# First edge loop of a two-layer graph network: one set of VectorE operations per group on second-stage outputs laid over two PSUM banks

### What does this kernel compute?

```python
a   = leaky_relu((m1_s @ W_alpha).reshape(e, 4, 16))
a   = sum(a * alpha_dot, axis=-1)                  # logits, 4 heads
ex  = exp(a - segment_max(a, dst)[dst])
alpha = ex / segment_sum(ex, dst)[dst]
...
val_s, val_v = gated(m1_s @ Ws_val, m1_v @ Wv_val)
m2_s, m2_v = _cg_tp(val_s, val_v, y0, y1, w2_...)  # products with y0, y1
hs = m2_s @ Ws_vlin                                # 64 values
hv = einsum('ecx,cd->edx', m2_v, Wv_vlin)          # 32 x 3 values
agg = segment_sum(alpha * concat(hs, hv), dst)
```

### What does the change do?

Banks 5 and 6 become one tensor `pair` of 1024 columns. The second-stage outputs of the four tiles stand at columns 0, 192, 384 and 576 of it, without gaps. `half`, called twice, becomes `values`, called once for all four tiles, behind a wait for the whole second stage. The scan, until now between the halves, comes behind it. The transposed logits move to columns 896 to 1023, the end of bank 6, and their transpose gets one more wait.

```diff
-        banks = [... for i in range(8)]
+        banks = [... for i in range(5)]
+        pair = ctx.enter_context(nc.psum_tensor("bank5_6", [P, 1024], F32))
+        banks += [pair[:, 0:512], pair[:, 512:1024], ctx.enter_context(nc.psum_tensor("bank7", [P, 512], F32))]
...
+        logits_T = pair[0:16, 896:1024]
...
-                def half(t, q, y, b):
-
-                    ts2, o = slice(2 * b, 2 * b + 2), banks[5 + b][:, 0:384].rearrange("p (t c) -> p t c", t=2)
-                    dve.wait_ge(stage2, 2 * t.n + (b + 1))
-                    a = ch.link(dve.tensor_tensor(
-                        hv[:, ts2, :].rearrange("p t (x c) -> p t x c", c=C), rep(o[:, :, D:192], 2, 3),
-                        rep(y[:, ts2, 1:4], 3, C), ALU.mult))
+                def values(t, q, y):
+
+                    o = pair[:, 0:768].rearrange("p (t c) -> p t c", t=TG)
+                    dve.wait_ge(stage2, 2 * (t.n + 1))
+                    a = ch.link(dve.tensor_tensor(comp(hv, 0), rep(o[:, :, D:192], 2, 3), yx(y, 1), ALU.mult))
                     ch.link(dve.tensor_tensor(
-                        ha[q][:, ts2, 0:S].rearrange("p t (h c) -> p t h c", h=H),
+                        ha[q][:, :, 0:S].rearrange("p t (h c) -> p t h c", h=H),
                         o[:, :, 0:64].rearrange("p t (h c) -> p t h c", h=H),
-                        rep(ha[q][:, ts2, D:D + H], 3, 16), ALU.mult))
+                        rep(ha[q][:, :, D:D + H], 3, 16), ALU.mult))
                     ch.wait(a)
-                    return ch.link(dve.tensor_tensor(hv[:, ts2, :], hv[:, ts2, :], o[:, :, S:D], ALU.add))
+                    a = ch.link(dve.tensor_tensor(hv[:, :, :], hv[:, :, :], o[:, :, S:D], ALU.add))
+                    return a
...
                     if tail:
                         dve.wait_ge(exped, t.n + 1)
-                        half(t, q, y, 0)
+                        last = values(t, q, y)
                     if mid:
                         dve.wait_ge(big_in[m.slot], m.loads(80))
-                        dve.tensor_tensor_scan(run_max[:, :], cut[m.slot][:, 0:P], banks[5][0:16, 384:512], -OFF,
+                        dve.tensor_tensor_scan(run_max[:, :], cut[m.slot][:, 0:P], logits_T, -OFF,
                                                ALU.add, ALU.max).then_inc(logit_read, 1)
                     if tail:
-                        last = half(t, q, y, 1)
                         ch.wait(last)
...
-                        pe.transpose(banks[5][0:16, 384:512], a_e[m.slot % 2][:, :], ident[:, :])\
-                            .then_inc(logit_T, 1)
+                        need(pe, agg_out, 2 * (m.n - 1))
+                        pe.transpose(logits_T, a_e[m.slot % 2][:, :], ident[:, :]).then_inc(logit_T, 1)
...
                         for j in range(TG):
-                            o = banks[5 + j // 2]
-                            c = 192 * (j % 2)
+                            o, c = pair, 192 * j
```

More of the change, by code:

```diff
@@ L171, in build @@
         carry0 = dram("carry0", (NT + 1, AGG0))
-        banks = [ctx.enter_context(nc.psum_tensor(f"bank{i}", [P, 512], F32)) for i in range(8)]
+        banks = [ctx.enter_context(nc.psum_tensor(f"bank{i}", [P, 512], F32)) for i in range(5)]
+        pair = ctx.enter_context(nc.psum_tensor("bank5_6", [P, 1024], F32))
+        banks += [pair[:, 0:512], pair[:, 512:1024], ctx.enter_context(nc.psum_tensor("bank7", [P, 512], F32))]
         W = sb("W", [P, weights_at["_width"]])
@@ L603, in _ @@
                     ch.wait()
-        edge_loop_0(nc, ctx, sem, banks, W, wt, ident, one, rbf_w, ins, rbf_parts, edge_cut, src_table, dst_table,
+        edge_loop_0(nc, ctx, sem, banks, pair, W, wt, ident, one, rbf_w, ins, rbf_parts, edge_cut, src_table, dst_table,
                     agg0, NG)
@@ L614, in build, with edge_loop_0 @@
         node_step_1(nc, ctx, sem, banks, wt, ident, agg1, out, X1, row_idx1, node_a, degree, NK)
-def edge_loop_0(nc, ctx, sem, banks, W, wt, ident, one, rbf_w, ins, rbf_parts, edge_cut, src_table, dst_table,
+def edge_loop_0(nc, ctx, sem, banks, pair, W, wt, ident, one, rbf_w, ins, rbf_parts, edge_cut, src_table, dst_table,
                 agg0, NG):
```

### What does the profiler show before the change?

The page is one execution under the profiler, slowest core; times in us unless marked ns, Lnnn a source line. Parts: engine busy times, 40 slices in busy tenths (PEclk is TensorE's granted clock), DMA queues, the critical chain, the costliest instruction groups (busy, mean ns, idle before and its releaser), DMA issues. The chain is left out here.

```text
span 9544.5 us, 209517 instructions
## 1 busy us (share of the span) xinstructions
PE 7741.5 (81%) x44836; PEld 6099.8 (64%) x45251; DVE 8045.5 (84%) x20383; ACT 6239.5 (65%) x18922; POOL 6378.6 (67%) x5685
## 2 busy tenths in 40 slices
PE   0838888888888888888888888498888888888845
PEld 0528888788788787887787787244555555555534
DVE  3559999999999999999999999455888888887844
ACT  2428888888888888888888888222555555555521
POOL 0477777777777777777777776432777777776756
PEclk9999999999999999999999999555889888988977
DMA  5324444444444444444444443211787777887753
GB/s 185 110 73 113 111 110 112 110 110 112 109 112 111 110 112 111 110 112 110 111 111 109 112 112 98 90 48 53 252 256 253 254 255 256 256 254 248 256 142 95
DMA packets 1028439, 1374.42 MB, mean 144 GB/s; under 512 B 258787, under 2 KB 714726, under 8 KB 1026342
## 3 DMA queue, kind: packets, MB, share of 16 engines
q0 software_dynamic: 268480, 460.88, 20.3%
q1 hardware_dynamic: 416998, 440.07, 15.7%
q10 hardware_dynamic: 342912, 472.92, 13.7%
HBM read 843.20 MB, written 529.96 MB: 144 GB/s over the span
## 5 line engine op out<-in xcount | busy, mean ns | idle before, releaser
L702 POOL DMA_INDIRECT feat<-src_table,e_pack x1664 | 2071.7, 1245 | 902.5 <-issue 458.1
L1578 POOL DMA_INDIRECT m_gs<-conv_table,m_pack x1664 | 1799.1, 1081 | 837.7 <-issue 594.4
L702 POOL DMA_INDIRECT feat_d<-dst_table,e_pack x1664 | 1835.2, 1103 | 507.1 <-issue 504.3
L1689 PE MATMUL bank<-m_mid,m_eq 128*128 128x384 f32 x3328 | 1401.5, 572 | 0.0
L1689 PEld LDWEIGHTS bank<-m_mid,m_eq 128*128 128x128 f32 x3328 | 696.9, 220 | 537.2 <-issue 283.4
L1028 PE MATMUL bank<-ident,stg 128*128 128x128 f32 (+1 forms) x4992 | 744.9, 308 | 279.6 <-DVE stg L742 279.6
L921 ACT ACTIVATE st<-bank 128x512 f32<-128x512 f32 (+1 forms) x1248 | 670.6, 592 | 439.7 <-PE bank L1028 346.5
L950 PE MATMUL bank<-ha,eq 128*128 128x164 f32 x3328 | 617.7, 332 | 347.7 <-issue 345.2
L1661 ACT ACTIVATE m_mid<-m_u,m_pack 128x64 f32<-128x64 f32 x1664 | 442.5, 336 | 698.2 <-DVE m_u L1619 654.9
L1652 ACT ACTIVATE m_orow<-bank 128x384 f32<-128x384 f32 x1664 | 716.8, 483 | 276.2 <-PE bank L1689 269.8
L1028 PEld LDWEIGHTS bank<-ident,stg 128*128 128x128 f32 (+1 forms) x4992 | 634.1, 154 | 383.5 <-DVE stg L742 379.6
(11 more groups left out here) (303 smaller groups left out, 21020.4 us busy)
## 6 DMA issues: line engine op xcount, KB each, us to landing
agg<-m_orow ACTq DMA_DIRECT2D x832, 384.0 KB
agg<-orow ACTq DMA_DIRECT2D x416, 336.0 KB
e_drow<-in_dst_flat SPq DMA_DIRECT2D x416, 256.0 KB
m_drow<-in_dst_flat SPq DMA_DIRECT2D x416, 256.0 KB
e_xs<-rbf_parts SPq DMA_DIRECT2D x832, 48.0 KB
m_xs<-rbf_parts SPq DMA_DIRECT2D x832, 48.0 KB
feat<-src_table,e_pack POOLq DMA_INDIRECT x1664
feat_d<-dst_table,e_pack POOLq DMA_INDIRECT x1664
```

Source lines behind the costliest of these rows:

```text
L702: pool.indirect_dma_start(out=out[:, j, 0:D], out_offset=None, in_=table, in_offset=bass.IndirectOffsetOnAxis(ap=idx[s][:, col + j:col + j ...
L1578: pool.indirect_dma_start(out=gs[s][:, j, :], out_offset=None, in_=conv_table, in_offset=bass.IndirectOffsetOnAxis(ap=idx[s][:, j:j + 1], ...
L1689: pe.matmul(banks[3 + j][:, 0:AGG1], eq[t.slot][:, j, :], mid_[t.slot][:, j, :], start=True, stop=True).then_inc(summed, 1)
```

### What were the times without the change?

| item | before |
|---|---|
| median of 3 runs | 9512.44 us (9512.21 to 9519.04) |
| profiled execution: its own time | 9546.32 us |
| profiled execution: span | 9544.5 us |
| busy over the span: PE, DVE, ACT, POOL | 81%, 84%, 65%, 67% |
| a stretch of 1000 us of the first edge loop (2400 to 3400 us), busy: PE, PEld | 874.44 us, 799.87 us |
| the same stretch, busy: DVE, ACT, POOL | 985.24 us, 844.22 us, 736.57 us |
| the same stretch: granted TensorE clock | 0.97 |
| DVE waits at L802 for PE, 2000 to 4000 us | 17.8 us in 25 waits |
| executions of L802 in 2000 to 4000 us (three per group) | 468, or 156 groups |

### What happened to the run time?

Change in run time: +7.3%.

The changed kernel takes 10215.55 us (median of 6 runs, 10198.06 to 10224.37) where the kernel before takes 9515.74 us (9496.99 to 9532.45): 1.0733 times as long, 95% interval 1.0718 to 1.0749. It is slower by 700 us, or 1.68 us in each of 416 groups. The profiled execution has a span of 10205.2 us.

The account below looks back on a forecast made before the run. VectorE was taken to bound the first edge loop; 0.24 us saved per group times 416 groups gave 100 us, less at most some 10 to 20 us for TensorE: 9410 us, 8 in 10 between 9385 and 9455 us.

Parts of the forecast that it names:

- VectorE limits the first edge loop: In the first edge loop VectorE is the limit, busy 985 of 1000 us, TensorE 874, ScalarE 844.
- Merging takes 0.24 us per group off VectorE: From the first L770 to L830, half as many operations plus the scan's move cut 1.87 us to 1.63 us.
- the 100 us forecast: Whole-kernel gain in the first edge loop: 0.24 us per group times 416 groups.
- 10 to 20 us off for TensorE: Deduction from the gain for TensorE's slower stretches, at most some 10 to 20 us.
- the scan between the addition and the product saves the wait for the result: At L830, behind its L778: start 0.26 us after the operation ahead instead of 0.37 us, part of the saving.
- Does anything give it back?: Check of VectorE's waits on second stage, logits' transpose and TensorE: matmuls end 0.69 us early, L802 waits 17.8 us, small.
- The sum: Whole kernel: 100 us gained, at most some 10 to 20 us taken off for TensorE, forecast 9410 us.
- The way to the other side: TensorE falls behind, VectorE waits for the whole second stage per group, 0.35 us net, near 9650 us; slower: 0.04.

### Why the prediction of 9410 us was wrong and the kernel took 10215 us

The main cause: the change takes away a pause of about 0.1 us on VectorE, at the head of a row of operations with both operands in SBUF, and without that pause GpSimd's gathers are kept out for most of the row. Before, the product with the exponentials stood right behind the addition that makes its operand, and waited for the result. With the scan moved in between, it starts at once, and VectorE runs unbroken from that product through nine more operations (a scan among them), all with both operands in SBUF. A gather issued in the product takes 4.6 us (142 of 205 between 1400 and 5400 us), until VectorE reaches its reduction, which has one operand, or 3.4 us (the other 63), until the end of the sixth operation behind the product; before, gathers issued in this row took 1.0 to 1.3 us. The gathers of the second table rose from a mean of 1.11 to 1.94 us (their number and size are the same), GpSimd's row of gathers per group then fills the whole period, and VectorE waits 122 us in 1000 for gathered rows where it waited for none. Moving the scan alone, in the kernel before, gave 10281 us (one run); the changed kernel with a wait added behind the product gave 9422 us, and with the scan put ahead of the merged operations 9391 us.

The Trainium skill bears on this in "SBUF — State Buffer", section "Who interferes with whom": a VectorE instruction with two SBUF inputs contends with a GpSimd instruction that reads SBUF, one with at most one SBUF input, outside the modes that use two ports, does not. The run with the exponentials in PSUM (9703 us, one run) agrees: the gathers, which read their row numbers from SBUF, fell from 4.57 to 0.957 us where they start in that product.

Point by point:

- VectorE limits the first edge loop: right before the change (985 of 1000 us busy), and no longer true after it (862 of 1000).
- Merging takes 0.24 us per group off VectorE: right. The stretch went from 1.87 to 1.59 us, 0.28 us. Where the gathers were not held up the kernel did get faster: with the scan ahead of the merged operations by 121 us (9390.72 after 9511.19 us). That this lies near the 100 us forecast is partly chance. The pause is kept there, so that by the prediction's own terms 0.24 less 0.11, 0.13 us per group, was to be gained, 54 us. The stretch is 1.68 us, 0.19 us or 79 us in all less, and between 400 and 5400 us VectorE waited 11.8 us instead of 42.5 for TensorE ahead of its products with the tables, where the prediction took 10 to 20 us off for TensorE.
- That the scan between the addition and the product saves the wait for the result: right as a duration, 0.11 us, and it was booked as pure gain. This is the step that failed. The wait was idle time for VectorE alone: with a wait there, gathers issued in the row behind it got in at the end of the operation that they met, without it they passed up to nine such ends. The runs put its worth at some 790 us, the distance between the changed kernel with a wait behind the product (9422 us) and without (10216 us).
- "Does anything give it back?": the prediction followed the waits between VectorE and TensorE alone. Its judgement there held: the layout, the wait for all four tiles and the added wait together made a ratio of 0.9995. GpSimd does not stand in it at all. It was busy for only 737 of 1000 us, but its gathers plus the 0.3 us between them already took 918 of 1000 us before, so its real slack was about 1 us per group (82 us over 78 groups). The change made the four gathers of the second table 3.3 us longer per group (1109 to 1936 ns each) and those of the first 0.7 us shorter (1248 to 1062 ns), 2.6 us net. Less the slack that is some 1.5 us, near the 1.7 us that a group lost.
- The sum: 100 us off 9512 us is 9412 us, so that the 10 to 20 us taken off the gain for TensorE are not in the 9410 us.
- The way to the other side (TensorE falling behind, 9650 us): not what happened. VectorE does wait, 1.7 us per group (122 us over 70), but for gathered rows.

The loss adds up: 1000 us hold 78 groups before (12.8 us each) and some 69 after (14.5 us each), so 1.7 us per group over 416 groups, 700 us.

That TensorE's granted clock (1.00 is 2.4 GHz throughout, 0.50 is 1.2 GHz) fell from a mean of 0.97 to 0.86 in the stretch from 2400 to 3400 us follows from this: TensorE waits longer for VectorE's products (76.7 us at L1011 in 1000 us, none of it in the list before), and with only the pause put back the clock is at 1.00.

What stays open is why the head of the row matters so much. In the kernel before, between 1400 and 5400 us, all 178 gathers issued in the first product with y behind the pause, and all 135 issued in the second, got in at the end of that same operation. In the changed kernel 276 gathers stood waiting at the end of each of these two, and not one got in, though the operations follow one another at the same 0.47 us. The operations of this row are recorded as 0.55 us long behind a pause and as 0.54 us without one; but VectorE makes the same products once more in each step, on the gathered features and without a pause at the head, and there they are 0.55 us long too, while gathers take up to 3.2 us even in the kernel before. The runs show that the pause decides, not by what means.

### What carries over to other kernels?

Before a wait on one engine is taken out, look at what the other engines do in it; where GpSimd issues indirect gathers beside VectorE, read the gathers' durations against VectorE's timeline, not only GpSimd's busy share. A long row of VectorE operations with both operands in SBUF and no pause at its head is the thing to avoid, once what it holds up exceeds GpSimd's slack; one operation that waits for its own predecessor's result, kept or put in on purpose, cost 0.1 us and saved 1.9 us per group here. When operations are merged, keep the order of what stands between them and their reader, and try the merge and the move apart: here the merge with the pause kept gained 1.1%, and the move alone lost 8% (one run).

### What did the runs show of the hardware that was not expected?

- A gather is held up only at its start. With the exponentials in PSUM, all 252 gathers that began in that product took 0.96 us, though operations with two SBUF operands followed during them.
- VectorE is hardly slowed by gathers that get in: its 128x384 operations are recorded at 0.55 us and start 0.47 us apart, against 0.54 us and 0.47 us where the gathers are kept out. In these rows the delay falls on GpSimd alone.
- The hold-up can reach over ten operations, 3.6 us, and its end is sharp: of the 142 gathers of the changed kernel that take over 4 us between 1400 and 5400 us, nine in ten end 0.903 to 0.910 us behind the start of the reduction L758.
